# A graph network: degrees counted inside the sort, selection tables and first layer norm in one loop

**Trace summary.** How to read it: one execution, slowest core, us unless ns; L and a number is a source line. 1 busy time by engine, 2 the same in 40 slices (tenths; PEclk the granted TensorE clock), 3 DMA queues, 4 the chain that set the end, 5 groups by cost and what they waited for, 6 DMA issues and landing times.

```text
span 7223.4 us, 163531 instructions
## 1 busy us (share of the span) xinstructions
PE 5411.0 (75%) x43696; PEld 5071.1 (70%) x43697; DVE 5543.9 (77%) x9369; ACT 4069.8 (56%) x7347; POOL 4612.9 (64%) x4327
## 2 busy tenths in 40 slices
PE   6640103998999979978856766667997997997887
PEld 4110003998999979978856666667997997997887
DVE  6999685555999945579957777776996996886998
ACT  3000375444999944445523443436997997996554
POOL 3778203776655167677737777756775775775774
PEclk9985556999999989999977777778998998998999
DMA  2003375665666556568833333334664664554665
GB/s 66 1 18 114 105 224 181 178 179 150 220 215 213 193 156 178 170 203 247 245 115 89 90 91 90 90 88 140 175 176 130 176 175 134 167 170 134 200 200 175
DMA packets 668125, 1094.33 MB, mean 151 GB/s; under 512 B 137071, under 2 KB 138503, under 8 KB 667929
## 3 DMA queue, kind: packets, MB, share of 16 engines
q1 hardware_dynamic: 529944, 962.81, 39.7%
q0 software_dynamic: 137984, 129.13, 11.4%
HBM read 705.25 MB, written 386.18 MB: 151 GB/s over the span
## 4 chain that ended last, share of the span: by engine, by line
PE 28%; POOL 27%; DVE 16%; issue 14%; DMA 9%; ACT 5%; DVEq 1%; SPq 0%; ACTq 0%; POOLq 0%
PE pC L1517 21%; POOL ring L638 12%; POOL ring L627 8%; POOL sorted_d L645 7%; DMA ring<-table,src_row 7%; PE pB L1536 4%; PE pA L1526 2%; ACT hh L759 2%; DVE var L1214 2%; DVE z L1230 2%; DMA sel_room<-sel_d 2%; ACT sq L788 1%; DVE asum L1221 1%; DVE mean L1266 1%; DVE z L1234 1%
## 5 line engine op out<-in xcount | busy, mean ns | idle before, releaser
L627 POOL DMA_INDIRECT ring<-table,src_row x3136 | 3188.7, 1017 | 1962.2 <-DMA table<-tnew 827.5
L1517 PE MATMUL pC<-ring,sel 128*128 x25088 | 2983.3, 278 | 866.9 <-DMA ring<-table,src_row 672.4
L1517 PEld LDWEIGHTS pC<-ring,sel 128*128 128x128 f32 x25088 | 2884.1, 193 | 990.4 <-issue 968.1
L743 ACT CAST sel<-sel_room 128x2048 f32<-128x2048 uint8 x784 | 1482.9, 1892 | 428.3 <-DMA sel_room<-sel_d 247.8
L1221 DVE TENSOR_TENSOR asum<-pC,own 128x512 f32<-128x512 f32 x784 | 535.9, 684 | 640.8 <-PE pC L1517 640.4
L772 ACT COPY aT<-pA 128x512 f32<-128x512 f32 x784 | 446.2, 569 | 580.9 <-PE pA L1526 580.9
L788 ACT ACTIVATE sq<-xc 128x512 f32<-128x512 f32 x392 | 245.4, 626 | 877.2 <-DVE xc L1268 877.1
L1230 DVE TENSOR_TENSOR z<-pB,dinv 128x512 f32<-128x512 f32 x784 | 539.8, 689 | 252.3 <-PE pB L1536 241.2
L645 POOL DMA_INDIRECT sorted_d<-asum,aT x392 | 531.4, 1356 | 232.4 <-issue 127.6
L766 ACT ACTIVATE tnew<-xc,dinv 128x64 f32<-128x64 f32 x2352 | 591.7, 334 | 1.6 <-DVE xc L1288 1.6
L638 POOL DMA_INDIRECT ring<-table,src_key x392 | 452.0, 1153 | 208.9 <-issue 119.2
(11 more groups left out here) (226 smaller groups left out, 7649.4 us busy)
## 6 DMA issues: line engine op xcount, KB each, us to landing
table<-tnew SPq DMA_DIRECT2D x882, 256.0 KB
sel_room<-sel_d SPq DMA_DIRECT2D x784, 256.0 KB
own<-table SPq DMA_DIRECT2D x784, 256.0 KB
xres<-xnew SPq DMA_DIRECT2D x294, 256.0 KB
xt<-xres SPq DMA_DIRECT2D x294, 256.0 KB
xt<-in_x SPq DMA_DIRECT2D x196, 256.0 KB
ring<-table,src_row POOLq DMA_INDIRECT x3136
sel_d<-sel_room SPq DMA_DIRECT2D x98, 256.0 KB, 2.0
```

The costliest lines, as they stand in the source:

```text
L627: pool.indirect_dma_start(ring[:, (b % RB) * U + j, :], None, table[k - 1], bass.IndirectOffsetOnAxis(ap=row["src"][:, b * U + j:b * U + j ...
L743: nc.scalar.copy(sel32[:, q % 2].rearrange("p k n -> p (k n)"), sel[:, q].rearrange("p k n -> p (k n)")).then_inc(s["f_sel"], 1)
L1517: ins = nc.tensor.matmul(pC[q % 2][:, j * D:j * D + width], sel32[:, q % 2, 2 * j + e, :], columns[:, bass.ds(spot[2 * j + e], width)], st ...
```

**Starting point.**

| | before |
|---|---|
| time, median of 3 | 7245.45 us (7225.44 to 7260.91) |
| time of the profiled execution | 7225.18 us |
| span of the profiled execution | 7223.4 us |
| TensorE (matmul) busy | 5411.0 us, 75% |
| VectorE busy | 5543.9 us, 77% |
| ScalarE busy | 4069.8 us, 56% |
| GpSimd busy | 4612.9 us, 64% |
| mean granted TensorE clock | 0.883 |

**Reference program.**

```python
def _layernorm(x, axis=-1, eps=1e-05):
    m = jnp.mean(x, axis=axis, keepdims=True)
    v = jnp.var(x, axis=axis, keepdims=True)
    return (x - m) / jnp.sqrt(v + eps)
...
    # a graph convolution (layers 0, 1 and, four times, 3)
    deg = jax.ops.segment_sum(jnp.ones_like(src, dtype=x.dtype), dst, num_segments=n)
    dinv = jnp.where(deg > 0, jax.lax.rsqrt(deg), 0.0)
    norm = dinv[src] * dinv[dst]
    h = x @ W
    agg = jax.ops.segment_sum(h[src] * norm[:, None], dst, num_segments=n)
...
    # attention (layer 2): sums go by rows = src
    att = jnp.exp(jnp.clip(jnp.einsum('ehd,ehd->eh', q, k), -10.0, 10.0))
    att_norm = jax.ops.segment_sum(att, rows, num_segments=n_nodes)
    out = jax.ops.segment_sum(out_e, rows, num_segments=n_nodes)
...
h = jnp.maximum(_layernorm(x, axis=-1), 0.0)
x = x + _L0_gnn_ref(h, ..., edge_index)      # two convolutions and a gate
h = jnp.maximum(_layernorm(x, axis=-1), 0.0)
x = x + _L1_gnn_ref(h, edge_index, ...)      # two convolutions
h = jnp.maximum(_layernorm(x, axis=-1), 0.0)
x = x + _L2_gnn_ref(h, ..., edge_index)      # attention, sums by src
h = jnp.maximum(_layernorm(x, axis=-1), 0.0)
x = x + _L3_gnn_ref(h, edge_index, ...)      # four convolutions, each with a layer norm
```

**Change tried.** The degrees are found inside the sort: for each tile only the 48 blocks near it are compared (the edges are sorted by destination), and the products add into PSUM. The old loop over 98 steps of one-hot rows stays only on the path of the general stages. The quantities behind the gate are computed from group totals of the sort instead of from the sorted list. The sorted list itself is scattered in two parts, 294 tiles ahead of the gate and 98 tiles inside CONV_GATE, one with each step, and it is read back and worked on ahead of CONV_B. The selection tables are made in the loop of the first layer norm. In that loop the mean is taken off by a product on TensorE with 64 I - J, after a transpose, so ScalarE copies the transposed tile, and VectorE reads the centred values from PSUM. In the attention stage the counting row of VectorE's comparison lies in PSUM, and the transposes use one PSUM bank instead of two.

```diff
-            with sp.Fori(0, NG // 2) as h:
-                for u in range(2):
-                    sp.wait_ge(s["sel_made"], h * 2 + u + 1)
-                    sp.dma_start(sel_d[bass.ds(h * 2 + u, 1)].rearrange("a p c -> p (a c)"), sel_pairs[:, u]).then_inc(sel_out[u], 16)
-            for u in range(2):
-                sp.wait_ge(sel_out[u], 16 * (NG // 2))
-            sp.wait_ge(s["sorted_out"], 16 * NT)
-            sp.dma_start(sorted_lay, sorted_d.rearrange("(c p e) w -> p c (e w)", p=TP, e=P)).then_inc(s["sorted_in"], 16)
...
+                if k == FIRST:
+                    live, m, q, turn = at(n, u, it, 1)
+                    if live:
+                        after(sp, "sel_made", k, m)
+                        sp.dma_start(sel_d[m:m + 1].rearrange("a p c -> p (a c)") if isinstance(m, int) else sel_d[bass.ds(m, 1)].rearrange("a p c -> p (a c)"), sel_pairs[:, q]).then_inc(sel_out[q], 16)
...
+                    if k == CONV_GATE:
+                        sp.wait_ge(s["sorted_out"], 16 * NT)
+                        sp.dma_start(sorted_lay, sorted_d.rearrange("(c p e) w -> p c (e w)", p=TP, e=P)).then_inc(s["sorted_in"], 16)
...
-            for t in range(NT):
+            def sort_scatter(t):
+                pool.indirect_dma_start(sorted_d, bass.IndirectOffsetOnAxis(ap=posi[:, t:t + 1], axis=0), pair[:, t, :], None).then_inc(s["sorted_out"], 16)
+
+            for t in range(EARLY):
                 if t % RT == 0:
                     pool.wait_ge(s["pos_ready"], t // RT + 1)
                     pool.sem_inc(s["go"], 1)
-                pool.indirect_dma_start(sorted_d, bass.IndirectOffsetOnAxis(ap=posi[:, t:t + 1], axis=0), pair[:, t, :], None).then_inc(s["sorted_out"], 16)
+                sort_scatter(t)
...
+                        if k == CONV_GATE:
+                            pool.wait_ge(s["pos_ready"], NR)
+                            pool.sem_inc(s["go"], 1)
                         for b in range(NIT):
                             fast_gather(k, b)
+                            if k == CONV_GATE:
+                                sort_scatter(EARLY + b)
...
+            def enter(k, n, u, it):
+
+                live, m, q, turn = at(n, u, it, 0)
+                if live:
+                    after(act, "f_trans", k, m)
+                    after(act, "f_mm", k, m, 2)
+                    nc.scalar.copy(aT[:, q % 2, :], pA[q % 2][:]).then_inc(s["f_evac"], 1)
+                live, m, q, turn = at(n, u, it, 1)
+                if live:
+                    after(act, "f_mm", k, m)
+                    after(act, "f_var", k, m, 2)
+                    nc.scalar.activation(sq[:, q % 2, :], apart[q], ACT.Square).then_inc(s["f_sq"], 1)
+                live, m, q, turn = at(n, u, it, 2)
+                if live:
+                    after(act, "f_var", k, m)
+                    nc.scalar.activation(std[:, q, :], var[:, q, :], ACT.Sqrt, bias=eps[:, 0:1], scale=1.0 / D).then_inc(s["f_std"], 1)
+                live, m, q, turn = at(n, u, it, 3)
+                if live:
+                    after(act, "f_out", k, m)
+                    if not isinstance(m, int) or m >= S4:
+                        act.wait_ge(st_h[q], 16 * turn)
+                    for j in range(GB):
+                        ins = nc.scalar.mul(hh[:, q, j * D:(j + 1) * D], tnew[:, q, j * D:(j + 1) * D], root[:, bass.ds(m * GB + j, 1)])
+                    ins.then_inc(s["f_h0"], 1)
...
-                    nc.scalar.copy(aT[:, q8 % 2, :], pA[q8 % 2]).then_inc(s["a_ev"], 1)
+                    nc.scalar.copy(aT[:, q8 % 2, :], pA[0]).then_inc(s["a_ev"], 1)
...
+                def degree_hot(c):
+                    w = min(CH, NT - c * CH)
+                    dve.wait_ge(s["h_used"], NCH + max(c - 1, 0))
+                    nc.vector.tensor_tensor(near_hot[:, c % 2, 0:w, :], near_d[:, c * CH:c * CH + w].unsqueeze(2).to_broadcast([P, w, NEAR]),
+                                            iota_b[:, 0:NEAR].unsqueeze(1).to_broadcast([P, w, NEAR]), ALU.is_equal)
+                    nc.vector.tensor_tensor(node_hot[:, c % 2, 0:w, :], lo_d[:, c * CH:c * CH + w].unsqueeze(2).to_broadcast([P, w, P]),
+                                            iota_b[:, 0:P].unsqueeze(1).to_broadcast([P, w, P]), ALU.is_equal).then_inc(s["h_ready"], 1)
...
+                    degree_hot(c)
...
-            with dve.Fori(0, NIT) as t:
-                onehots(t)
...
-            def select(h, u):
-                nc.vector.tensor_tensor(sel[:, u].rearrange("p (b k) n -> p k b n", k=2),
-                                        dloc[:, :, bass.ds((h * 2 + u) * GB, GB)].unsqueeze(3).to_broadcast([P, 2, GB, P]),
-                                        iota_b[:, 0:P].unsqueeze(1).unsqueeze(1).to_broadcast([P, 2, GB, P]), ALU.is_equal).then_inc(s["sel_made"], 1)
-            for u in range(2):
-                select(0, u)
-            with dve.Fori(1, NG // 2) as h:
-                for u in range(2):
-                    dve.wait_ge(sel_out[u], h * 16)
-                    select(h, u)
...
+            def sorted_columns():
+
+                dve.wait_ge(s["sorted_in"], 16)
+                lay = sorted_lay.rearrange("p (e w) -> p e w", w=2)
+                nc.vector.tensor_copy(src_layf, lay[:, :, 0])
+                nc.vector.tensor_copy(dst_layf, lay[:, :, 1]).then_inc(s["srt_f"], 1)
+                locals_of(1, first_src, onehot_src)
+                dve.wait_ge(s["srt_t"], 1)
+                nc.vector.tensor_copy(key["dst"][:], pA[1][:, 0:NT])
+                ins = nc.vector.tensor_copy(key["src"][:], pA[0][:, 0:NT])
+                ins.then_inc(s["late_done"], 1)
...
-                                            iota_b[:, 0:P].unsqueeze(1).unsqueeze(1).to_broadcast([P, 2, GB, P]), ALU.is_equal).then_inc(s["a_sel"], 1)
+                                            iota_ps.unsqueeze(1).unsqueeze(1).to_broadcast([P, 2, GB, P]), ALU.is_equal).then_inc(s["a_sel"], 1)
...
+            def enter(k, n, u, it):
+
+                live, m, q, turn = at(n, u, it, 2)
+                if live:
+                    after(dve, "f_sq", k, m)
+                    after(dve, "f_std", k, m, S4)
+                    nc.vector.tensor_reduce(var[:, q, :], b3(sq[:, q % 2, :]), AX_X, ALU.add).then_inc(s["f_var"], 1)
+                live, m, q, turn = at(n, u, it, 0)
+                if live:
+                    if not isinstance(m, int) or m >= S4:
+                        dve.wait_ge(sel_out[q], 16 * turn)
+                    nc.vector.tensor_tensor(sel[:, q].rearrange("p (b k) n -> p k b n", k=2),
+                                            dloc[:, :, bass.ds(m * GB, GB)].unsqueeze(3).to_broadcast([P, 2, GB, P]),
+                                            iota_b[:, 0:P].unsqueeze(1).unsqueeze(1).to_broadcast([P, 2, GB, P]), ALU.is_equal).then_inc(s["sel_made"], 1)
+                live, m, q, turn = at(n, u, it, 2)
+                if live:
+                    link = linker("chn", k, m, N_LINKS[k])
+                    r = rstd[:, q, :]
+                    after(dve, "f_std", k, m)
+                    link(nc.vector.reciprocal(r, std[:, q, :]))
+                    link(nc.vector.tensor_tensor(r, r, dinv[:, bass.ds(m * GB, GB)], ALU.mult))
+                    landed(dve, st_t, T_STORES, k, m, q, turn, lag=S4)
+                    after(dve, "f_h0", k, m, S4)
+                    nc.vector.scalar_tensor_tensor(b3(tnew[:, q, :]), b3(apart[q]), 0.0, spread(r), ALU.max, ALU.mult).then_inc(s["f_out"], 1)
...
+            def degrees(c):
+
+                w = min(CH, NT - c * CH)
+                pe.wait_ge(s["h_ready"], NCH + c + 1)
+                if c == 0:
+                    pe.wait_ge(s["cnt_in"], -(-NT // 64))
+                    for h in range(2):
+                        nc.tensor.matmul(pC[h][:, 0:NBLK // 2], zero_b, later_b[:, 0:NBLK // 8].unsqueeze(1).to_broadcast([P, 4, NBLK // 8]), start=True, stop=False, skip_group_check=True)
+                for j in range(w):
+                    t = c * CH + j
+                    base = (t // U - BACK + 1) * GB
+                    for h in range(2):
+                        a, b = max(base, h * NBLK // 2), min(base + NEAR, (h + 1) * NBLK // 2)
+                        if a < b:
+                            ins = nc.tensor.matmul(pC[h][:, a - h * NBLK // 2:b - h * NBLK // 2], node_hot[:, c % 2, j, :], near_hot[:, c % 2, j, a - base:b - base],
+                                                   start=False, stop=t == NT - 1, skip_group_check=True)
+                ins.then_inc(s["h_used"], 1)
+                if c == NCH - 1:
+                    pe.wait_ge(s["h_used"], 2 * NCH)
+                    pe.sem_inc(s["dst_done"], 1)
...
+            def sorted_columns():
+
+                pe.wait_ge(s["srt_f"], 1)
+                for h, lay in enumerate((src_layf, dst_layf)):
+                    for c in range(4):
```

(163 more changed lines are left out.)

187 lines of the change are left out of this document (87 added, 100 removed).

**Outcome.** Change in run time: -8.1%.

| | before | after |
|---|---|---|
| time, median | 7235.44 us (7218.65 to 7260.91, 4 runs) | 6651.79 us (6642.63 to 6663.62, 4 runs) |
| ratio to before | | 0.9192, 95% interval 0.9174 to 0.9211 |
| span of the profiled execution | 7223.4 us | 6655.0 us |
| VectorE busy | 5543.9 us | 5183.5 us |
| GpSimd busy | 4612.9 us | 4572.5 us |

The change makes the kernel 8.1% faster, by 584 us between medians and 568 us between the two profiled executions. That is more than the forecast's 465 us, and outside its range.

A forecast was written before the change was run, and what follows sets the result against it. The path before the first gather was taken as a row of single-engine stages, GpSimd's issue as pacing attention. Sum: -285 + 80 - 120 - 125 + 25 - 50 + 10 = -465, so 7245 becomes 6780 us, range 6680 to 6880.

The forecast's parts named there:

- the main step: Stretch from 200 to 1175 us before the first gather: a row of stages each leaning on one engine; 450 us earlier.
- Counting out, comparisons in: Before the first selection table: 285 us of degree counting go; comparisons in the sort and longer gate arithmetic add 80.
- Tables, norm and the breaks: Before the first gather: merged loop 430 us instead of 550 (-120); breaks of 65 and 60 us go (-125).
- The attention stage: VectorE's counting row in PSUM disturbs GpSimd less: 0.1 us on 784 gathers, up to 80 us, counted as -50.
- The late scatters and the sorted list: A quarter of the scatters in the gated convolution costs about 10 us; some 25 us return ahead of the third convolution.
- The rounds: The four rounds at the kernel's end: the forecast's sum has no term for them.
- The other side: Merged loop: tables, norm stores and scatters collide, 8 us a group, gated convolution held up; about 7300 us; slower: 0.02.

**Why the prediction was wrong.**

**The direction and the main step were right.** The forecast said that everything ahead of the first gather stands in a row on the path, and that taking the counting loop out and laying tables and norm over each other gives it back almost whole. The first gather came 478 us earlier (1178.6 to 700.2 us), against 450 forecast. The counting loop off the path, and tables and norm side by side, are thus the main cause of the measured 584 us. Two runs show the parts. With the old counting loop run again beside the new way the kernel took 6907.24 us, 255 more than the changed kernel. With tables and norm in two loops it took 6756.69 us, 105 more.

**Counting out, comparisons in: -205 forecast, -226 measured** to the first selection table (510.2 to 283.7 us). From the sort's last position to the degrees' square roots the kernel before took 292 us, which holds the loop that was counted as 285; the changed one takes none. The comparisons inside the sort put its last position from 176 to 215 us, and the stretch from the square roots to the first table grew from 42 to 70 us. That is 67 us, where 80 was allowed.

**Tables, norm and the breaks: -245 forecast, -252 measured,** but not by the reasons given. The forecast had 3.8 us of VectorE's work a group and a period of 4.4, with the idle time of the old norm kept. The work is 3.7 us, but the loop runs at 4.0, as VectorE is 94% busy in it: the table comparison fills most of the gaps in which VectorE used to wait for ScalarE. So the tables took 388 us instead of 430. And the forecast said that the scatters should end before the loop. They did not: the last table was ready at 671 us and the last early scatter started at 699, so that 29 us more passed before the first gather. The shorter loop and the scatters behind it partly cancel, and that the sum came within 7 us of the forecast is in part luck. The first gather waited for GpSimd. With all scatters put back ahead of it, it started at 826.5 us and the kernel took 6756.15 us; with the counting row of the merged loop's comparison in PSUM, which frees the scatters beside it of their stalls, it started at 682.0.

**The attention stage: -50 forecast, -128 measured. This is the step that failed,** and it makes 78 of the 103 us by which the traces differ from the forecast. The forecast said that VectorE would disturb GpSimd's gathers less once its comparison read the counting row from PSUM. That mechanism was right and its size wrong: the forecast took 0.1 us off the mean of 784 gathers, 78 us in all, and counted 50 of them. The groups of gathers, of the kernel before and then of the changed one:

```profile
L638 POOL DMA_INDIRECT ring<-table,src_key x392 | 452.0, 1153 | 208.9 <-issue 119.2
L638 POOL DMA_INDIRECT ring<-table,dst_key x392 | 436.4, 1113 | 121.1 <-issue 121.1
L651 POOL DMA_INDIRECT ring<-table,src_key x392 | 382.2, 975 | 209.2 <-issue 119.2
L651 POOL DMA_INDIRECT ring<-table,dst_key x392 | 379.7, 969 | 119.5 <-issue 119.5
```

The gather's own duration is the median, 0.944 us, and the means of 1.153 and 1.113 us before were made of some long ones, up to 3.05 us. After, the means are 0.975 and 0.969 us: 784 gathers x 0.161 us = 126 us. With 128 in place of 50 the sum would have been 6702 us, inside the range. The run with the counting row back in SBUF, and nothing else changed, took 6786.93 us, 135 more than the changed kernel.

What stalls GpSimd is VectorE's comparison with both operands in SBUF: a gather or scatter that starts inside it ends some 0.8 us after it does. The Trainium skill, "SBUF — State Buffer", section "Who interferes with whom", states that a VectorE instruction with two inputs in SBUF contends with a GpSimd instruction that reads SBUF, and that issue order decides who blocks. The traces agree on GpSimd's side: a scatter that starts inside such a comparison takes 2.38 us and one that starts outside 0.96, no scatter beside the merged loop took more than 0.97 us once the counting row lay in PSUM, and a gather that began 0.01 us ahead of the comparison kept its 0.95 us. They do not show VectorE held in turn: with the counting row in SBUF the 41 comparisons of the attention stage that began while a gather ran took 2.28 us in the median, as did the other 57.

**The late scatters and the sorted list: +35 forecast (10 and 25), +8 measured** for the first two convolutions. A scatter per step fits into GpSimd's idle time (395 us busy of 828 before, 498 of 837 after in the gated stage), which is 9 us longer. The work on the sorted list, from 2077 to 2099 us, runs while the first gathers of the third convolution (from 2073.8) are on their way, and costs next to nothing: that stage takes 539.1 us against 538.5.

**The rounds: 0 forecast, +29 measured between the traces.** No code of theirs changed. Each of the first three rounds takes either 556 to 559 us or 569 to 576 us. The kernel before has one at the longer time, the changed kernel has three, and each of the five further kernels that were traced has two. The difference lies between executions; what chooses the pace stays open. In all these traces the gathers of such a longer round take 36 to 42 us in sum over 0.944 us each, those of a shorter one 22 to 24; whether these stalls are the cause or follow from it is not shown. Without these 29 us the outcome would have lain further from the forecast, so they hid part of the miss.

**The other side** (a loop of 8 us a group, where tables, stores and scatters collide) did not come. The loop moved 260 GB/s, more than the 220 of the old norm, at 4.0 us a group.

**What to carry to other kernels.**

When GpSimd's indirect transfers set the pace, compare their mean duration with their median and look at what the long ones start beside. Here the difference was stall behind a wide VectorE comparison with both operands in SBUF, and moving one operand to PSUM won back 126 of the 148 us that the attention stage's gathers took above 0.944 us each. Two loops that each fill a different engine can be worth merging even when nothing is taken out of either; here 515 us became 384. After such a merger look anew for what ends last: here it was GpSimd's scatters, which stand ahead of the first gather on the same engine, and a quarter of them could go into a later stage in which GpSimd has idle time.

**What the runs showed of the hardware.**

- A table comparison of 128x2048 takes 2.28 us whether its second operand is in SBUF or in PSUM (2282 and 2277 ns), and beside it GpSimd passes 77 scatters per 100 us with the operand in PSUM and 51 with it in SBUF.
- The stall locks into step: in the changed kernel a loop period of 3.9 us held exactly one long scatter (2.4 us) and one short one (0.96 us), with 0.30 us of issue after each, so the scatters kept the loop's pace, two to a group.
- The rounds have two paces, 5.2 and 5.45 us a step, and each round keeps one of them nearly throughout. In the windows of the kernel before, the granted clock is 1.00 in both and the traffic is 175 and 168 GB/s:

```profile
5560.00:5900.00 340.00, 331.12 (x2865) 320.86 (x2864) 310.39 (x521) 327.60 (x781) 260.79 (x260) 1.00 0.61 175
6110.00:6450.00 340.00, 318.96 (x2750) 307.78 (x2749) 298.19 (x499) 315.41 (x745) 263.89 (x250) 1.00 0.58 168
```
